# Layer-0 projections and cluster scores as 512-row products turned back in halves, and a new order of the first layer on every engine

## The diff under test

- `project` becomes `columns1` and `project`: four products with the 64-column weights `wcat` (48 used, 16 zero) held still and 512 rows of `hT1` streamed, even chunks into the lower 64 partitions of a bank, odd chunks into the upper 64. ScalarE copies the bank to `colT` (`copy_columns1`), and four products with a 128x64 stack of two identities add the halves and turn them back to token-major. `dots` becomes `columns2` and `dots` in the same way, with `cenT` and `colD`.
- A modulation vector is turned into the bank that held its rows, and ScalarE copies it to `mod` (`take_mod`); before, VectorE copied 96 columns at once. The bank is now released by that copy.
- The rounded dense weights `wT[0]` are written by GpSimd, from `wf`, and no longer by ScalarE.
- TensorE, ScalarE and VectorE get a new order of these blocks.

```diff
...
 tmp_g = sb(l0, "tmp_g", [P, 2, DC, B], F32)
-wcat = sb(l0, "wcat", [P, DC, 3 * E0], F32)
+HALF = P // 2
+wcat = sb(l0, "wcat", [P, DC, HALF], F32)
+same_half = sb(l0, "same_half", [P, HALF], F32)
 bcat = sb(l0, "bcat", [P, 3 * E0], F32)
...
 BANK_P, BANK_U, BANK_M, BANK_D = 2, 3, 5, 6
-turned_c = ps[:, BANK_P, TB * 3 * E0:TB * 3 * E0 + 2 * DC * B]
-AT_MODS = TB * NCL
-turned_mods = [ps[:, BANK_M, AT_MODS + k * NM * B:AT_MODS + (k + 1) * NM * B] for k in range(2)]
+turned_c = ps[:, BANK_M, 0:2 * DC * B]
...
             pool.wait_ge(wf_done, c + 1)
+            nc.gpsimd.tensor_copy(wT[0][:, c, :], wf[:, c, :]).then_inc(w_hi, 1)
             pool.wait_ge(w_hi, c + 1)
...
             else:
-                act.wait_ge(projected, b)
+                act.wait_ge(qt_ps, b)
             for c in range(DC):
...
-                act.wait_ge(lgps, b)
+                act.wait_ge(dt_ps, b)
                 act.wait_ge(low2, DC * b)
...
+        def take_mod(m):
+            layer, which = MODS[m]
+            act.wait_ge(mods_ps, m + 1)
+            nc.scalar.activation(mod[layer][:, DC * which:DC * (which + 1), :],
+                                 ps[:, BANK_D + m % 2, 0:DC * B].rearrange("p (c b) -> p c b", b=B), ACT.Copy) \
+                .then_inc(mods_sb, 1)
+
+        def copy_columns1(b):
+            act.wait_ge(qt_ps, b + 1)
+            if b >= 1:
+                act.wait_ge(projected, b)
+            nc.scalar.activation(colT[:], ps[:, BANK_P, :], ACT.Copy).then_inc(qt_sb, 1)
+
+        def copy_columns2(b):
+            act.wait_ge(dt_ps, b + 1)
+            if b >= 1:
+                act.wait_ge(lgps, b)
+            nc.scalar.activation(colD[:], ps[:, BANK_M, :], ACT.Copy).then_inc(dt_sb, 1)
+
         def exponentials(b):
...
         copy_mod(1)
+        take_mod(0)
+        take_mod(1)
         modulated1(0)
+        copy_columns1(0)
         root1(1)
         normal1(1)
         copy_mod(2)
         copy_mod(3)
+        take_mod(2)
+        take_mod(3)
+        exponentials(0)
         modulated1(1)
-        exponentials(0)
         copy_mod(4)
         copy_mod(5)
-        root1(2)
-        normal1(2)
+        copy_columns1(1)
+        take_mod(4)
+        take_mod(5)
+        for k in range(B):
+            copy_rows(k)
+        copy_o(0)
+        exponentials(1)
         act.wait_ge(ld_ffn, 64)
         nc.scalar.activation(bias_hi[:], bias_r[0:ROW_LO + 1, :], ACT.Copy).then_inc(bias_hi_done, 1)
         act.wait_ge(consts, CONSTS)
         nc.scalar.activation(bias_p[0:1, :], bias_r[0:1, :], ACT.Copy).then_inc(bias_done, 1)
-        for k in range(B):
-            copy_rows(k)
-        copy_o(0)
+        root1(2)
+        root1(3)
+        normal1(2)
         copy_mod(6)
         copy_mod(7)
         modulated1(2)
-        root1(3)
+        take_mod(6)
+        take_mod(7)
         root2(0)
+        copy_columns1(2)
         normal1(3)
+        copy_o(1)
         act.wait_ge(cen_ps, 1)
         nc.scalar.activation(cenT[:], ps[:, BANK_U, 0:DC * NCL].rearrange("p (c k) -> p c k", c=DC),
                              ACT.Copy).then_inc(cenT_done, 1)
         for c in range(DC):
             act.wait_ge(w_ps, c + 1)
             nc.scalar.activation(wf[:, c, :], ps[:, BANK_U + (c + 1) % 2, :], ACT.Copy).then_inc(wf_done, 1)
-            nc.scalar.activation(wT[0][:, c, :], ps[:, BANK_U + (c + 1) % 2, :], ACT.Copy).then_inc(w_hi, 1)
+        exponentials(2)
         copy_mod(8)
         copy_mod(9)
-        exponentials(1)
-        modulated2(0)
+        take_mod(8)
+        take_mod(9)
         copy_mod(10)
         copy_mod(11)
-        copy_o(1)
+        take_mod(10)
+        take_mod(11)
+        modulated2(0)
         modulated1(3)
-        root2(1)
         for k in range(B, 2 * B):
             copy_rows(k)
+        copy_columns2(0)
         drain(0)
         drain(1)
+        copy_columns1(3)
         drain(2)
-        exponentials(2)
+        root2(1)
         drain(3)
+        exponentials(3)
+        copy_o(2)
         modulated2(1)
-        copy_o(2)
+        root2(2)
+        copy_columns2(1)
+        drain(4)
         clusters(0)
-        root2(2)
-        drain(4)
+        copy_o(3)
         drain(5)
         drain(6)
+        modulated2(2)
         drain(7)
-        exponentials(3)
-        modulated2(2)
-        copy_o(3)
-        clusters(1)
+        copy_columns2(2)
         root2(3)
         drain(8)
+        clusters(1)
         drain(9)
-        clusters(2)
         modulated2(3)
         drain(10)
+        copy_columns2(3)
         drain(11)
+        clusters(2)
+        drain(12)
         clusters(3)
-        for t in range(TB * (B - 1), NT):
+        for t in range(TB * (B - 1) + 1, NT):
             drain(t)
...
         statistics1(2)
-        dve.wait_ge(mods_ps, 6)
-        mods_finish(link, 0, turned_mods[0], MOD_GA, 6, tmp_g)
-        dve.sem_inc(mods_done, 1)
-        inverse1(2)
         dve.wait_ge(consts, CONSTS)
         outputs(0)
+        dve.wait_ge(mods_sb, 6)
+        mods_finish(link, 0, MOD_GA, 6, tmp_g)
+        dve.sem_inc(mods_done, 1)
+
+        scores(1)
         statistics1(3)
+        inverse1(2)
+        inverse1(3)
+        add_outputs(0)
+        statistics2(0)
         link(nc.vector.tensor_copy(clidf[:], clid[:]))
         dve.wait_ge(ld_ffn, 64)
         link(nc.vector.tensor_scalar(onehot, asg[:], clidf[:, 0:1], None, ALU.is_equal))
         dve.wait_ge(bias_hi_done, 1)
         nc.vector.tensor_tensor(bias_p[ROW_LO:ROW_LO + 1, :], bias_r[ROW_LO:ROW_LO + 1, :],
                                 bias_hi[ROW_LO:ROW_LO + 1, :].bitcast(F32), ALU.subtract).then_inc(bias_done, 1)
-        add_outputs(0)
-        statistics2(0)
-        inverse1(3)
-
-        scores(1)
+        outputs(1)
         normal2(0)
-        outputs(1)
-        dve.wait_ge(mods_ps, len(MODS))
-        mods_finish(link, 1, turned_mods[1], MOD_SA, 6, tmp_g)
-        dve.sem_inc(mods_done, 1)
+
+        scores(2)
         add_outputs(1)
         statistics2(1)
-
-        scores(2)
+        outputs(2)
         normal2(1)
-        outputs(2)
+        dve.wait_ge(mods_sb, len(MODS))
+        mods_finish(link, 1, MOD_SA, 6, tmp_g)
+        dve.sem_inc(mods_done, 1)
+
+        scores(3)
+        add_outputs(2)
+        statistics2(2)
+        outputs(3)
         cluster_logits(0)
-        add_outputs(2)
+        normal2(2)
         cluster_hits(0)
-        statistics2(2)
-
-        scores(3)
-        normal2(2)
-        outputs(3)
+        add_outputs(3)
+        statistics2(3)
         cluster_logits(1)
-        add_outputs(3)
+        normal2(3)
         cluster_hits(1)
-        statistics2(3)
         with_dense(0)
-
-        normal2(3)
         cluster_logits(2)
         with_dense(1)
         cluster_hits(2)
+        cluster_logits(3)
         with_dense(2)
-        cluster_logits(3)
         cluster_hits(3)
...
             if m >= 2:
-                pe.wait_ge(rows_copied, m - 1)
+                pe.wait_ge(mods_sb, m - 1)
             layer, which = MODS[m]
...
             pe.wait_ge(rows_copied, m + 1)
-            layer, which = MODS[m]
             for c in range(DC):
-                k = (which * DC + c) * B
-                last = nc.tensor.matmul(turned_mods[layer][:, k:k + B], mrow[:, m % 2, c * P:(c + 1) * P],
+                last = nc.tensor.matmul(ps[:, BANK_D + m % 2, c * B:(c + 1) * B], mrow[:, m % 2, c * P:(c + 1) * P],
                                         same_row[:, 0:B], start=True, stop=True)
             last.then_inc(mods_ps, 1)
-        def project(b):
-            pe.wait_ge(taken, chunk(1, b, DC - 1) + 1)
+        def columns1(b):
+
             if b >= 1:
                 pe.wait_ge(logits, b)
+            for c in range(DC):
+                pe.wait_ge(taken, chunk(1, b, c) + 1)
+                at = HALF * (c % 2)
+                last = nc.tensor.matmul(ps[at:at + HALF, BANK_P, :], wcat[:, c, :], hT1[:, c, :], start=(c < 2), stop=(c >= 2))
+            last.then_inc(qt_ps, 1)
+
+        def project(b):
+            pe.wait_ge(qt_sb, b + 1)
             for t in range(TB):
-                for c in range(DC):
-                    last = nc.tensor.matmul(ps[:, BANK_P, t * 3 * E0:(t + 1) * 3 * E0], hT1[:, c, t * P:(t + 1) * P],
-                                            wcat[:, c, :], start=(c == 0), stop=(c == DC - 1))
+                last = nc.tensor.matmul(ps[:, BANK_P, t * 3 * E0:(t + 1) * 3 * E0], colT[:, t * P:(t + 1) * P],
+                                        same_half[:, 0:3 * E0], start=True, stop=True)
             last.then_inc(projected, 1)
...
-        def dots(b):
-            pe.wait_ge(taken, chunk(2, b, DC - 1) + 1)
+        def columns2(b):
+
             if b >= 1:
                 pe.wait_ge(lg_done, b)
+            for c in range(DC):
+                pe.wait_ge(taken, chunk(2, b, c) + 1)
+                at = HALF * (c % 2)
```

(101 more changed lines are left out.)

## The computation

```python
mod = (_silu(L0_c) @ L0_wmod).reshape(B, 6, 1, -1)      # the same again for L1_c, L1_wmod
sa, ca, ga, sb, cb, gb = (mod[:, 0], ..., mod[:, 5])    # ga, gb: sign kept, size at least 0.25
h = _layernorm(x) * (1 + ca) + sa
q = einsum('bsD,Ddh->bsdh', h, Wq) + bq                 # 16 x 32; k and v: 16 each
k, v = h @ Wk + bk, h @ Wv + bv
p = softmax(q x k / 4, over k's 16)                     # only sums of q over the 32 heads are needed
o = sum_e p * v                                         # per token, 16 values, each repeated 32 times
x = x + ga * o_repeated
h = _layernorm(x) * (1 + cb) + sb
dots = softmax(h @ centroids.T / 0.1)                   # 64 clusters
hits = dots > 0.01
dense = h @ weight.T + bias                             # 512 -> 512
x = x + gb * where(any_cluster_hit_of_token & cluster_hit_by_any_token[assignments], dense, 0)
# then the second block: AdaLN, causal attention (32 heads, 8 kv heads), AdaLN, gated MLP of width 1792
```

## Where the time went without the edit

| | before |
|---|---|
| median of 3 runs | 2020.19 us |
| the profiled execution: span | 2023.9 us |
| TensorE busy in the span | 1912.2 us (94%) |
| VectorE busy | 1231.3 us (61%) |
| ScalarE busy | 1129.2 us (56%) |
| GpSimd busy | 455.0 us (22%) |
| 120 to 158 us: PE, DVE, ACT busy, granted clock | 34.25, 7.59, 13.11 of 38 us, 0.77 |
| 158 to 195 us | 30.75, 18.89, 12.11 of 37 us, 0.68 |
| 238 to 262 us | 4.17, 23.05, 12.56 of 24 us, 0.57 |

### Profiler output for the unedited kernel

The page is one execution under the profiler, slowest core; times in us unless marked ns, Lnnn a source line. Parts: engine busy times, 40 slices in busy tenths (PEclk is TensorE's granted clock), DMA queues, the critical chain, the costliest instruction groups (busy, mean ns, idle before and its releaser), DMA issues. The chain is left out here.

```text
span 2023.9 us, 30244 instructions
## 1 busy us (share of the span) xinstructions
PE 1912.2 (94%) x9355; PEld 1594.4 (79%) x9355; DVE 1231.3 (61%) x2968; ACT 1129.2 (56%) x2611; POOL 455.0 (22%) x456
## 2 busy tenths in 40 slices
PE   6898678999999999999999999999999967999999
PEld 4676456888888888888888888888888855788887
DVE  3645856666676666666666666666666636643434
ACT  4532356666666666666665666656666634523423
POOL 0311154132341312403234031240312120010110
PEclk7676879999999999999999999999999988999999
DMA  9100135556556454556745545455454455211010
GB/s 355 48 1 0 42 105 179 177 154 184 164 170 186 154 182 140 159 164 205 220 147 164 157 149 168 138 161 160 150 168 130 138 168 169 83 58 52 13 59 21
DMA packets 170380, 275.31 MB, mean 136 GB/s; under 512 B 18744, under 2 KB 111928, under 8 KB 170304
## 3 DMA queue, kind: packets, MB, share of 16 engines
q1 hardware_dynamic: 167760, 270.18, 42.8%
q10 hardware_dynamic: 2544, 4.19, 0.6%
HBM read 173.65 MB, written 100.66 MB: 136 GB/s over the span
## 5 line engine op out<-in xcount | busy, mean ns | idle before, releaser
L1621 DVE CUSTOM_DVE_ANT_0 ps<-ps,mask 128x512 f32<-128x512 f32 (+3 forms) x512 | 236.3, 524 | 337.7 <-PE ps L1347 337.7
L1308 PE MATMUL ps<-hA,wq 128*128 128x512 f32 x1536 | 386.1, 400 | 0.8 <-DVE qT L1606 0.8
L1380 PE MATMUL ps<-wo,oT 128*128 128x512 f32 x1536 | 369.8, 392 | 3.0 <-issue 1.6
L1513 ACT ACTIVATE pt<-pd 128x1280 fp32r<-128x1280 f32 x128 | 163.2, 1275 | 357.3 <-PE ps L1362 339.3
L1380 PEld LDWEIGHTS ps<-wo,oT 128*128 128x128 f32 x1536 | 285.8, 188 | 61.8 <-issue 1.8
L1308 PEld LDWEIGHTS ps<-hA,wq 128*128 128x128 f32 x1536 | 279.2, 188 | 57.6 <-issue 0.9
L1494 ACT ACTIVATE probs<-ps,nmax 128x512 f32<-128x512 f32 (+3 forms) x512 | 262.7, 532 | 48.0 <-DVE nmax L1621 48.0
L1362 PE MATMUL ps<-pt,V 128*128 128x512 f32 (+2 forms) x1152 | 253.5, 349 | 21.8 <-DVE pt L1645 21.8
L1502 ACT ACTIVATE probs<-probs,rinv 128x512 f32<-128x512 f32 (+3 forms) x512 | 246.2, 552 | 31.5 <-DVE rinv L1627 31.5
L1362 PEld LDWEIGHTS ps<-pt,V 128*128 128x128 f32 x1152 | 197.1, 190 | 49.6 <-issue 25.0
L1347 PE MATMUL ps<-kT,qT 128*128 128x512 f32 (+2 forms) x1152 | 224.9, 340 | 0.0
(11 more groups left out here) (207 smaller groups left out, 2634.9 us busy)
## 6 DMA issues: line engine op xcount, KB each, us to landing
turned_blocks<-tp SPq DMA_DIRECT2D x128, 640.0 KB, 3.0
pd<-turned_blocks SPq DMA_DIRECT2D x512, 160.0 KB, 3.2
wq_in<-in_L_attn_w_q_dram SPq DMA_DIRECT2D x16, 1024.0 KB, 6.2
wo_in<-in_L_attn_w_o_dram SPq DMA_DIRECT2D x16, 1024.0 KB, 7.0
wm<-in_L_wmod_dram SPq DMA_DIRECT2D x6, 2048.0 KB, 13.7
X<-in_L_attn_x_dram SPq DMA_DIRECT2D x4, 1024.0 KB, 10.9
wk_in<-in_L_attn_w_k_dram SPq DMA_DIRECT2D x16, 256.0 KB, 3.9
wv_in<-in_L_attn_w_v_dram SPq DMA_DIRECT2D x16, 256.0 KB, 4.2
```

Source lines behind the costliest of these rows:

```text
L1308: last = nc.tensor.matmul(ps[:, bank, :], w[i][:, c, cols], hT[k][:, c, b * S:(b + 1) * S], start=(c == 0 and n == 0), stop=(c == DC - 1 a ...
L1380: last = nc.tensor.matmul(ps[:, bank, :], oT[x_][:, b, h, r * P:(r + 1) * P], wo[y_][:, h, :], start=(h == 0 and n == 0), stop=(h == GQ - ...
L1513: nc.scalar.activation(flat(pt[0][:]), flat(pd[:, u % 2]), ACT.Copy).then_inc(phi_done, 1)
L1621: nc.vector.tensor_tensor_reduce(out=v, in0=v, in1=mask[:, TB * P - KEYS[i]:], scale=-1.0, scalar=3e38, op0=ALU.add, op1=ALU.min, accum_ou ...
```

## Expected

TensorE was taken to bound the kernel from 60 us to the end of the first layer. 10 us from the blocks plus 5 us from the order, less 1 us for round trips, gave 14 us: 2006 us, between 1993 and 2019.

## On the chip

About level: a run takes 0.31% less time than it did.

| | before | after |
|---|---|---|
| median of 20 runs | 2019.88 us | 2014.91 us |
| ratio, 95% interval | | 0.9969 (0.9959 to 0.9979) |
| the profiled execution: span | 2023.9 us | 2012.2 us |
| TensorE busy in the span | 1912.2 us | 1883.7 us |
| last linear tile ends | 237.9 us | 227.7 us |

By the ratio the kernel is faster by 6.3 us (0.0031 of 2019.88; the interval is 4.2 to 8.3 us, and the medians themselves lie 5.0 us apart), a little under half of the 14 us that were forecast.

What follows compares the result with a forecast made beforehand.

Steps and rivals of the forecast that it cites:

- What TensorE saves comes off the end almost one for one: From 60 us to the first layer's end: TensorE savings before linear(15) shorten the end almost one for one; tail stays.
- The price of a block: Projection or cluster scores of one batch: 5.2 us instead of 7.1 at low clock, about 2.7 instead of 3.67 at high.
- The saving on the blocks: Eight projection and cluster-score blocks: some 12 us saved, about 10 us counting because two lie where loads still run.
- The copy between the two parts: ScalarE's copy between products and turning back: mostly covered by linear tiles; 1 us taken off for extra round trips.
- The new order gives 5 us: Four updates put together, without dots between: VectorE's 7.74 us wait per batch and TensorE's 4.48 us wait; given 5 us.
- The strongest way to a slower kernel: Column halves do not overlap: a block costs 8.6 us at low clock, kernel about 2030 us; slower given chance 0.10.

## Afterwards

### Why the forecast gain of 14 us came out at 6

**The main cause.** The new products and the higher clock freed TensorE of 32.1 us up to the last linear tile, but its idle time there grew by 22.0 us, from 39.0 to 61.0; 10.1 us were left in the profiled executions, and the timed kernel gained 6.3 us (ratio 0.9969). The largest new wait is for VectorE's cluster logits: 16.4 us in three waits (9.77, 5.58 and 1.03 us), where the kernel before had none. The product block of batch 1 writes the bank from which VectorE reads the scores of batch 0, so it must wait until `cluster_logits(0)` is done. In the changed kernel TensorE reaches it at 144.8 us. VectorE's new order has that step behind the small attention of batch 3 and does it at 154 us, although the scores had been ready since 118 us. Timeline of VectorE of the changed kernel:

```profile
108.26 0.57 DVE L672 TENSOR_TENSOR o_t<-red 128x64 f32<-128x64 f32 x1
129.14 0.18 DVE L639 RECIPROCAL rstd<-rstd 128x4 f32<-128x4 f32 x1 [20.30 <-ACT rstd L409]
...
153.50 0.23 DVE L672 TENSOR_TENSOR o_t<-red 128x64 f32<-128x64 f32 x1
153.65 0.42 DVE L688 TENSOR_REDUCE cred<-ps 128x4 f32<-128x256 f32 x1
154.10 0.42 DVE L689 TENSOR_TENSOR lg<-ps,cred 128x256 f32<-128x256 f32 x1
```

VectorE had been idle for 20.3 us until 129.1 us, and in the last 10.8 us of that the step could have run; moved ahead, it did run at 119.2 us. With this step and that of batch 2 moved ahead (and one copy on ScalarE, which gained nothing), the waits for the logits fell from 16.4 to 1.0 us, TensorE's idle time from 61.0 to 47.1 us, and the kernel took 1999.85 us, 0.9869 of the kernel before. That shows that these waits held back the larger part of what was lost. Of the 22.0 us of new idle time 8.1 us are left there; the largest single item is the wait for VectorE's cluster selection (`topc`), 1.2 us in the kernel before and 7.3 us here.

**"What TensorE saves comes off the end almost one for one" failed.** This was the step that broke the forecast. TensorE of the kernel before was called all but continuously busy from 60 us to the last linear tile. It was busy for 157.9 of these 177.9 us; the other 20.0 us were waits for ScalarE and VectorE, the longest of them 4.5 us:

```profile
60.00:237.90 177.90, 157.88 (x675) 111.46 (x674) 99.41 (x187) 66.43 (x104) 28.63 (x20) 0.73 0.00 1
```

Of 32.1 us saved, 10.1 arrived. Even with the new products alone in the old order, where the logits stand at their old place, 25.3 us were saved and 8.6 us arrived, at a ratio of 0.9960, because the idle time grew by 16.8 us. There it is spread: 5.6 us of waits for ScalarE's eight new copies, 5.0 us for ScalarE ahead of the gate rows (`G`), 3.1 us more for VectorE's normalised tiles. In both orders, then, shortening TensorE's side uncovered waits for the other engines.

**The price of a block was right in kind, and too high at the low clock.** (A block is the projection or the cluster scores of one batch; the low clock is the 1.2 GHz level, the high one 2.4 GHz.) The forecast had 5.2 us at the low clock: 3.4 us for two rounds of products with both column halves at once, and 1.8 us for eight short records. The first term measured 3.42 us; the second 1.00 us, the time it also took at the high clock, because a linear tile stood between the two parts and the clock was high by then. At the high clock 2.7 us were forecast and 1.94 + 1.00 us measured. That the two halves run together is read from a comparison: eight records in two column halves took 1.94 us, and the modulation products, 16 records in four column groups, took 1.92 to 1.95 us at the high clock, which is two rounds again. The Trainium skill, TensorEngine Tiling (Array Packing), section When to Use Tiling, names this move for a streamed operand of at most 64 columns: swap the two operands and tile the columns in two. The trace agrees: two products run in the time of one.

**The saving on the blocks was put at 12 us and measured 18.4 us** (48.6 to 30.2 us), because six of the eight old blocks ran wholly or mostly at the low clock (6.1 to 7.1 us) and of the 512-row parts of the new ones only four did (3.0 to 3.6 us).

**The clock was left out.** The linear tiles behind the blocks fell from 65.4 to 58.4 us with no edit, and the modulation products from 19.6 to 15.8 us. For the linear tiles this comes from the new products and not from the order: they took 67.6 us with the old products in the new order, and 60.6 us with the new products in the old order. This helped, and was hidden by the waits.

**The copy between the two parts was rightly taken as mostly covered.** TensorE waited 1.5 us for these copies in the changed kernel, where linear tiles or other products stand between most of the pairs; 1 us was taken off for it.

**"The new order gives 5 us" failed.** This was to come from the four updates of a batch (the products that add the attention output to `X`) put together. With the old products the new order took 2045.14 us, 1.009 of the kernel before, so it cost 18 us. With the new products it brought nothing that shows: 0.9969 with it, 0.9960 without. VectorE's wait of 7.74 us between the updates had stood in two of the four batches and not in each, and TensorE's wait of 4.48 us in one. Putting the updates together did shorten the 7.74 us, to 2.6 us in batch 2 and 3.9 us in batch 3, but the block that used to stand there now stood behind them and waited for the logits.

**The strongest way to a slower kernel**, halves that do not overlap, did not come about.

**What stays open.** The profiled executions lie 11.7 us apart in span, 10.1 us of it in the first layer, and the timed runs 6.3 us. The profiled execution of the kernel before (2025.6 us) lies 5.8 us above the median of its 20 runs, that of the changed kernel (2014.0 us) 1.0 us below its own; what a shorter execution of the kernel before does differently no trace here shows. The modulation vectors by way of ScalarE and the weight cast on GpSimd were in every changed kernel that was run and never put back alone. So the 0.9% that the order cost and the 0.4% that the products gave each include them, and that they are off the path is not shown.

### What to carry to other kernels

Before a saving on a busy engine is booked in full, list the waits inside its busy stretch and ask what each engine that ends them would be doing when the engine arrives earlier. In a fixed program order, a step that frees a buffer for another engine belongs right behind the point where its input is ready, not where its own result is needed: here a 0.8 us step, on an engine that had stood idle while its input lay ready, held TensorE for 9.8 us. Time a new order and a new operation apart as well as together, since here the order without the operation cost 0.9%, the operation without the order gave 0.4%, and the operation in the mended order gave 1.3%.

### What the runs showed of the hardware

TensorE's clock did not follow its busy share. Stretches of 20 us, first of the kernel before and then of the kernel after (us, busy us of PE, PEld, DVE, ACT, POOL, granted clock, DMA share, GB/s):

```profile
180.00:200.00 20.00, 18.29 (x58) 12.88 (x58) 9.71 (x19) 4.65 (x8) 4.67 (x4) 0.50 0.00 1
```

```profile
160.00:180.00 20.00, 18.60 (x87) 12.19 (x85) 8.29 (x21) 9.64 (x15) 4.61 (x4) 1.00 0.00 1
```

In both, TensorE was busy for over nine tenths. In the first it was granted 0.50, the 1.2 GHz level, in the second 1.00, the 2.4 GHz level. Nor is it a matter of the waits inside the first stretch: from 185.2 us, behind the last of them, the kernel before ran a block of 32 records of 64 streamed columns, two updates and a linear tile without a gap, and was granted 0.50 all the way.

```profile
185.20:200.40 15.20, 15.20 (x51) 11.49 (x49) 7.08 (x17) 0.00 (x0) 0.00 (x0) 0.50 0.01 1
```

The closest pair has the same order and the same wait of 9.8 or 9.9 us ahead of it: the second block of cluster scores, first with the old products put back into the new order, then in the changed kernel.

```profile
162.50:175.40 12.90, 12.83 (x46) 10.98 (x46) 1.92 (x5) 0.00 (x0) 0.00 (x0) 0.52 0.01 1
```

```profile
154.50:165.40 10.90, 10.82 (x42) 6.68 (x43) 3.51 (x11) 2.90 (x4) 0.00 (x0) 0.86 0.00 0
```

Both blocks ran at the low level (7.06 and 3.42 us). The linear tile behind the old one still took 5.16 us, the tile behind the new one 3.01 us, as at the high level. But the old products do not always go with the low level: the block at 218.40 us of the kernel before took 3.68 us, and the tile behind it 2.99 us. What the clock goes by stays open here. The Trainium skill, TensorE: Matmul & The Clock Gate, section What's actually happening, says that the clock is throttled by default and that recent activity of the array releases it. The trace agrees that there are two levels; a busy share of over nine tenths in the profile stood beside either of them.
